# A routed layer worked in two tiles of eight batches, beside the small heads' last slots and the wide heads' first

## The chip, the cores and the metric

The kernel runs on one core of a Trainium2 chip. The metric is the device time of one execution in microseconds (us), and lower is better. The engines are named as the profile names them: PE multiplies matrices, PEld loads its weights, DVE, ACT and POOL work on vectors, and SP issues transfers. Each takes its instructions strictly in the order in which they are written; semaphores tie the engines together.

## What is computed

A two-layer decoder on x of shape 16 batches x 128 tokens x 128. Layer 0 is self-attention with a low-rank key and value, causal cross-attention with rotary positions (16 heads of 8 each), and a routed layer. Layer 1 is self-attention with 16 heads of 64, masked cross-attention and a gated recurrence. A layernorm follows each. The change concerns the routed layer and what stands on both sides of it:

```python
weights = (x @ router_w)[..., 0] + router_b[0]      # one per token
topv, topi = jax.lax.top_k(weights, k)              # k = 16 of 128
sel_mask = (weights > topv[:, -1][:, None])         # the best 15
sel_idx = jnp.sort(topi[:, :k - 1], axis=1)
x_sel, pos_sel = x[bidx, sel_idx], position_ids[bidx, sel_idx]
hn = rmsnorm(x_sel, ln1)
q, kk, v = rope(heads(hn @ wq), pos_sel), rope(heads(hn @ wk), pos_sel), heads(hn @ wv)
o = softmax(q @ kk / sqrt(hd) + m_sel) @ v @ wo     # 15 x 15 for each batch and head
x1 = x_sel + o
x2 = x1 + gelu(rmsnorm(x1, ln2) @ w1) @ w2          # 128 -> 512 -> 128
out = zeros_like(x).at[bidx, sel_idx].set(x2 * w_sel[..., None]) + x * (1 - sel_mask)[..., None]
x = layernorm(x + out)
```

## The kernel before

All of x lies in one on-chip buffer `X` (tokens on the partitions, 16 batches of 128 columns). Five functions run one after the other, each in a block of its own; between two blocks every engine meets the others at a barrier.

`small_head_attention` (named layer0) runs both small-head attentions as one software pipeline over 32 items, 16 batches times 2 attentions, in slots t = -8 to 39. In a slot every engine does one stage of several items: scores of one, values of an earlier one, projection and layernorm of one earlier still. From slot 32 on no scores are left, and the pipeline drains. The tail of each of the last 16 items ranks the tokens of its batch: PE makes the router's weights (L508), spreads them (L511), counts the larger ones by products with ones (L516), and takes out the 15 best tokens by a product with the 0/1 matrix `sel` (L522); L604 transposes the new batch for the next item's ranking. DVE does the residual sum (L757), the comparisons (L792 to L800), `sel` (L806) and the layernorm's moments (L783, L785). This chain goes batch by batch through slots 24 to 39.

`routed_ffn` then works on the 16 x 16 chosen rows as two tiles of 128 rows, both in every instruction: two tiles side by side on the columns. PE gathers (L960 to L983), and multiplies 15 times by a repeat matrix so that each chosen token's key, and later its value, stands beside all the rows of its batch (L1005, products of 128 by 256, eight PSUM banks in turn). DVE multiplies keys by queries (L1175), sums over the 8 columns of a head (through the helper at L1115), makes the softmax, multiplies the values by the weights (L1199) and adds the 15 of them (helper L1112, part on POOL). Then follow the output product (L1016), the first residual sum, an RMS norm whose power runs on POOL (L1102), the hidden product (L1027), GELU out of tanh (ACT L1073 and L1076, DVE L1234 to L1244), the second product (L1034), the scatter back to 16 batches (L1042, after a spread on DVE), and sum, moments and normalising of all 16 batches in four groups of four (L1270 to L1287, POOL L1106, ACT L1081).

`wide_head_attention` runs 16 batches in slots i = -3 to 18 with register loops in the middle. A DMA on SP's queue copies each batch of `X` to `xs` (L1330); PE transposes it (L1425), projects 16 heads of queries and keys in two halves (L1370), makes scores of 8 heads (L1343), transposes the probabilities (L1351), and multiplies values (L1361). DVE does the maximum (L1495), the subtraction (L1498), the sum (L1503), its inverse (L1507) and the keys' way out of PSUM (L1513); ACT the exponentials (L1434), the probabilities out of PSUM (L1439), queries (L1447), values (L1455) and outputs (L1461); POOL normalises (L1558). Scores and subtraction alternate strictly, since there is one pair of banks for the scores:

```python
                after(pe, sub_ready, 2 * b + u)                     # scores: behind the last subtraction
...
                after(dve, pt_done, 2 * b + u - 1)                  # subtraction: behind the transposes
                nc.vector.tensor_tensor(sb["P"][:, u, :, :], unit, bc(sb["mx"][:], 2, S), ALU.subtract)\
                    .then_inc(sub_ready, 1)
```

## Time and profile before

| what | value |
|---|---|
| median of 3 runs | 727.25 us (725.28 to 728.42) |
| profiled execution, its own time | 724.82 us |
| its span | 723.0 us |
| mean granted clock of PE | 0.92 of full |
| small heads until the drain's last slots | 0 to 221.4 us |
| end of the drain | 221.4 to 249.0 us |
| routed layer | 249.0 to 315.6 us |
| wide heads, fill | 315.6 to 352.05 us |
| wide heads, steady, to the end of the block | 352.05 to 560 us |
| layer 1's cross-attention and the recurrence | 560 to 723 us |

The profile is one execution. Rows of a timeline give start, duration, engine, line, operation, output and inputs, shape and count, and in brackets how long the engine sat idle before and what released it. PEclk 1.00 is 2.4 GHz and 0.50 is 1.2 GHz.

### The profile page before, as it was taken

Reading aid. Unit: us, or ns where it says so; the run is one execution under the profiler, and the core shown is the slowest. Engines: PE = TensorE matmul, PEld = TensorE weight load, DVE = VectorE, ACT = ScalarE, POOL = GpSimd, SP = SyncE. Lnnn points to the kernel's source line nnn. Section 1 sums busy time; section 2 is a strip of 40 time slices with the busy share of each in tenths; the row PEclk is TensorE's granted clock in tenths of the full one; section 3 lists DMA queues with packets and bytes.
Section 4 is the critical chain, followed back from the end, with each engine's and each line's share of the span. In section 5 each row is a group of like instructions: output and inputs, shape, how many; then the busy total and the mean of one; then the engine's idle time right before and its main releaser. Section 6 shows DMA issues by size and latency. Waiting matters only on the chain. (4 is left out here: it accounts for less than half of the span.)

```text
span 723.0 us, 19000 instructions
## 1 busy us (share of the span) xinstructions
PE 576.0 (80%) x7226; PEld 462.7 (64%) x7246; DVE 494.0 (68%) x1168; ACT 386.1 (53%) x806; POOL 293.5 (41%) x497
## 2 busy tenths in 40 slices
PE   1689889999997582647999999999995588998750
PEld 1467677777665471436878888888874366777640
DVE  5458887778885377547676777777773367887427
ACT  1478766556653020135766666667562456766523
POOL 1315566545433231012454454555554334453215
PEclk9999999999999596769999999999998569999985
DMA  4356654232110000000000000000000322211001
GB/s 133 96 160 176 177 142 94 50 82 54 46 39 2 1 0 0 0 12 8 5 5 8 4 4 7 4 4 4 1 1 1 87 52 69 67 46 40 1 1 59
DMA packets 43515, 31.50 MB, mean 44 GB/s; under 512 B 2992, under 2 KB 41648, under 8 KB 42800
## 3 DMA queue, kind: packets, MB, share of 16 engines
q1 hardware_dynamic: 43008, 30.18, 16.0%
q8 instruction: 50, 0.82, 0.5%
q10 hardware_dynamic: 432, 0.29, 0.2%
q14 instruction: 25, 0.20, 0.1%
HBM read 9.49 MB, written 1.05 MB: 15 GB/s over the span
## 5 line engine op out<-in xcount | busy, mean ns | idle before, releaser
L732 DVE TENSOR_REDUCE mx<-banks 128x8 f32<-128x1024 f32 x96 | 117.4, 1223 | 64.7 <-PE banks L419 64.4
L1558 POOL TENSOR_TENSOR P<-P,rinv 128x1024 f32<-128x1024 f32 x32 | 60.7, 1897 | 87.5 <-DVE rinv L1507 87.5
L1370 PE MATMUL banks<-xT,loaded_last 128*128 128x128 f32 x512 | 68.7, 286 | 0.4 <-ACT xT L1482 0.4
L1370 PEld LDWEIGHTS banks<-xT,loaded_last 128*128 128x128 f32 x512 | 63.4, 199 | 2.5 <-ACT xT L1482 0.7
L613 ACT ACTIVATE P<-banks 128x1024 f32<-128x1024 f32 x48 | 49.5, 1031 | 24.1 <-PE banks L437 24.0
L613 ACT ACTIVATE PT<-banks 128x1024 f32<-128x1024 f32 x48 | 49.3, 1028 | 23.7 <-PE banks L437 23.4
L838 POOL TENSOR_TENSOR ve<-mv,eps 128x1 f32<-128x1 f32 x48 | 9.2, 191 | 122.4 <-DVE mv L785 122.4
L1447 ACT ACTIVATE QW<-banks,d_qbs,d_qs 128x128 f32<-128x128 f32 x128 | 48.1, 460 | 18.2 <-PE banks L1370 18.2
L437 PE MATMUL banks<-big,minus 64*128 64x128 bf16 x768 | 56.4, 224 | 0.0
L1503 DVE TENSOR_REDUCE rsum<-P 128x8 f32<-128x1024 f32 x32 | 39.0, 1220 | 21.9 <-ACT P L1434 21.9
L1439 ACT ACTIVATE PT<-banks 128x1024 f32<-128x1024 f32 x32 | 32.8, 1025 | 37.0 <-PE banks L1351 37.0
L432 PE MATMUL banks<-KW 64*128 64x128 bf16 x544 | 41.0, 228 | 3.8 <-ACT PT L613 2.7
L1343 PE MATMUL banks<-KW,QW 64*128 64x128 f32 x512 | 37.2, 284 | 8.1 <-DVE P L1498 7.6
L1498 DVE TENSOR_TENSOR P<-banks,mx 128x1024 f32<-128x1024 f32 x32 | 39.2, 1225 | 6.2 <-PE banks L1351 5.6
L878 POOL TENSOR_TENSOR big<-big 128x512 f32<-128x512 f32 x24 | 27.8, 1160 | 31.9 <-ACT big L634 22.7
L1343 PEld LDWEIGHTS banks<-KW,QW 64*128 64x128 f32 x512 | 31.4, 187 | 14.2 <-issue 11.9
L886 POOL TENSOR_TENSOR big<-big 128x512 bf16<-128x512 f32 x24 | 27.8, 1158 | 29.0 <-ACT big L720 15.1
L1495 DVE TENSOR_REDUCE mx<-banks 128x8 f32<-128x1024 f32 x32 | 39.0, 1220 | 0.4 <-PE banks L1343 0.4
L437 PEld LDWEIGHTS banks<-big,minus 64*128 64x128 bf16 x768 | 39.0, 98 | 0.0
L690 ACT ACTIVATE big<-banks 128x128 bf16<-128x128 bf16 x48 | 13.3, 278 | 45.7 <-PE banks L595 45.6
L1434 ACT ACTIVATE P<-P 128x1024 f32<-128x1024 f32 x32 | 34.1, 1067 | 4.3 <-DVE P L1498 3.7
L1361 PE MATMUL banks<-PT,VW 128*64 128x128 f32 x512 | 35.0, 279 | 1.1 <-ACT OT L1461 1.1
(318 smaller groups left out, 1574.7 us busy)
## 6 DMA issues: line engine op xcount, KB each, us to landing
KW<-big SPq DMA_DIRECT2D x102, 128.0 KB, 2.6
VW<-big SPq DMA_DIRECT2D x42, 128.0 KB, 2.6
loaded_last<-in_last_dram SPq DMA_DIRECT2D x2, 768.0 KB, 5.0
loaded_late<-in_late_dram SPq DMA_DIRECT2D x1, 1026.0 KB, 5.5
loaded_late<-in_late_dram SPq DMA_DIRECT2D x1, 1025.5 KB, 5.7
ctx<-in_ctxT_dram SPq DMA_DIRECT2D x1, 1024.0 KB, 5.0
QW<-in_repeat_dram SPq DMA_DIRECT2D x1, 1024.0 KB, 5.7
kmask<-in_mask_BxS_ik_dram SPq DMA_DIRECT2D x1, 1024.0 KB, 5.4
```

The lines of the kernel that those rows point to most:

```text
L432: nc.tensor.matmul(T_ps[:, j, e * S:(e + 1) * S], st[rows, 4 * g + e, 1, cols], st[rows, 4 * g + e, 0, cols], start=not causal, stop=False ...
L437: last = nc.tensor.matmul(T_ps[:, j, e * S:(e + 1) * S], sb["minus"][rows, 4 * g + e, :], sb["mT"][rows, b % 2, :], start=False, stop=True ...
L613: nc.scalar.activation(probs[b % 2][:, u, :, :].rearrange("p h q -> p (h q)"), T_ps.rearrange("p a c -> p (a c)"), ACT.Exp).then_inc(exp_r ...
L732: nc.vector.tensor_reduce(sb["mx16"][:, :, 4 * g:4 * g + 4], S_ps.rearrange("p j (e k) -> p j e k", k=S), op=ALU.max, axis=AX.X).then_inc( ...
L1343: last = nc.tensor.matmul(S_ps[:, e, a * S:(a + 1) * S], sb["QW"][rows, p, HP * u + a, :], keys[rows, p, HP * u + a, :], start=True, stop= ...
L1361: last = nc.tensor.matmul(O_ps[e * HW:(e + 1) * HW, a * S:(a + 1) * S], values_sb[:, p, HP * u + a, e * HW:(e + 1) * HW], sb["PT"][:, u, H ...
L1370: last = nc.tensor.matmul(bank[:, e * S:(e + 1) * S], weight[:, pair * 128:(pair + 1) * 128], sb["xT"][:, q, :], start=True, stop=True)
L1447: last = nc.scalar.activation(sb["QW"][:, q, pair, :], (bank_a, bank_b)[c][:, e * S:(e + 1) * S], ACT.Identity, bias=sb["d_qbs"][:, pair:p ...
L1495: nc.vector.tensor_reduce(sb["mx"][:], unit, op=ALU.max, axis=AX.X).then_inc(max_ready, 1)
L1498: nc.vector.tensor_tensor(sb["P"][:, u, :, :], unit, bc(sb["mx"][:], 2, S), ALU.subtract)\
L1503: nc.vector.tensor_reduce(sb["rsum"][:, u, :], sb["P"][:, u, :, :], op=ALU.add, axis=AX.X)\
L1558: nc.gpsimd.tensor_tensor(sb["P"][:, u, :, :], sb["P"][:, u, :, :], bc(sb["rinv"][:, u, :], 2, S), ALU.mult).then_inc(p_ready, 1)
```

## The change

`routed_ffn` becomes a class `RoutedLayer` whose steps are methods called with a tile (0: batches 0 to 7, 1: batches 8 to 15). Every instruction handles one tile, half as wide as before. The steps are placed at the ends of other stages' slots:

- Tile 0, from the gather to the first residual sum, in the small heads' slots 32 to 39, since its eight batches have been ranked by then. Tile 1 starts when the last batch has been ranked.
- Between the two stages, the rest of tile 0 (hidden product to layernorm) alternates with tile 1's gather, keys, softmax and values.
- The rest of tile 1 lies in the wide heads' slots -1 to 4, which begin with the batches of tile 0: first sum in slot 0, GELU in 1, scatter in 2, layernorm in 2 to 4. It shares PSUM bank 7 with the wide heads' key projections, which wait for it in slots 0 to 3 (`late_bank_free`).

Small heads and wide heads share one block, so that two of the barriers go. The wide heads' loops are written out slot by slot, and PE transposes `X` itself; `xs` and its 16 transfers are gone.

```diff
+            if routes and t == N + 2:
+                layer.tensor(pe, 0, "keys", 0, 1)
...
+            if routes and t == N + 3:
+                layer.vector(dve, 0, "keys", 2, 3)
+                layer.vector(dve, 0, "shifted")
+            if routes and t == N + 4:
+                layer.vector(dve, 0, "sums")
+                layer.vector(dve, 0, "values", 0, 1)
...
-def routed_ffn(nc, ps_all, sb, X, late_loaded):
+class RoutedLayer:
...
+    def banks(self, tile, late):
+        at = (5, 6) if tile == 0 else (7, 7) if late else (0, 1)
+        return self.ps_all[:, at[0], :], self.ps_all[:, at[1], :]
...
+                js = self.PARTS[part]
                 for j in range(js.start, js.stop):
+                    last = nc.tensor.matmul((a, b)[part % 2][:, (j - js.start) * D:(j - js.start + 1) * D],
+                                            self.repeat[:, j, :], source, start=True, stop=True)
...
+    def late_bank_free(self, pe, slot):
+        if slot in (0, 1, 2, 3):
+            done = {0: "x1", 1: "hidden_sb1", 2: "y0", 3: "y1"}[slot]
+            pe.wait_ge(self.ev[1][done], self.nth[done])
...
         @block.tensor
         def _(pe):
-            pe.wait_ge(late_loaded, 16 * LATE_LOADS)
+        layer.tensor(pe, 1, "gather")
+        layer.tensor(pe, 0, "normed")
+        layer.tensor(pe, 0, "hidden")
+        layer.tensor(pe, 1, "mask")
+        layer.tensor(pe, 0, "biases")
+        layer.tensor(pe, 1, "keys", 0, 1)
+        layer.tensor(pe, 0, "second")
+        layer.tensor(pe, 1, "keys", 2)
+        layer.tensor(pe, 0, "scatter", 0, 1)
+        layer.tensor(pe, 1, "keys", 3)
...
-                    pe.wait_ge(x_loaded[p], (half + 2) * 16)
+                layer.normalised(pe, b)
-                    nc.tensor.transpose(bank_a[:, 0:S], xs[:, p, :], sb["ident"][:]).then_inc(xt_done, 1)
+                nc.tensor.transpose(bank_a[:, 0:S], X[:, b, :], sb["ident"][:]).then_inc(xt_done, 1)
...
+            if i == 1:
+                layer.scalar(act, 1, "tanhs")
...
+        layer.vector(dve, 1, "gather")
+        layer.vector(dve, 0, "normed")
+        layer.vector(dve, 1, "rotate")
+        layer.vector(dve, 0, "gate")
+        layer.vector(dve, 1, "keys", 0)
+        layer.vector(dve, 0, "gated")
+        layer.vector(dve, 1, "keys", 1)
+        layer.vector(dve, 0, "second sum")
+        layer.vector(dve, 1, "keys", 2)
+        layer.vector(dve, 0, "sum of 0")
+        layer.vector(dve, 0, "moments of 0")
...
+            if i == 1:
+                layer.vector(dve, 1, "gate")
...
+            if i == 1:
+                layer.vector(dve, 1, "gated")
+            if i == 2:
+                layer.vector(dve, 1, "moments of 0")
...
-        small_head_attention(nc, "layer0", banks, sb, X, [self0, cross0], later_loads=later_loads, late_loaded=late_loaded)
-        routed_ffn(nc, banks, sb, X, late_loaded)
-        wide_head_attention(nc, ps, sb, X, xs, late_loaded)
+        with ExitStack() as early, nc.Block() as block:
+            small_head_attention(nc, block, early, "layer0", banks, sb, X, [self0, cross0], later_loads=later_loads,
+                                 late_loaded=late_loaded, layer=layer)
+            wide_head_attention(nc, block, early, ps, sb, X, layer)
```

How the order moves is shown at three places. PE before, in the drain's slots 35 and 36: ranking products only (`wt` are a batch's router weights, `XG` the comparisons, `sel` the chosen tokens).

```order
L560 MATMUL banks<-loaded_second,ONT 128x128
L522 MATMUL banks<-sel,X 128x16 [waits layer0_rank_step,layer0_chosen_ready]
L604 MATMUL banks<-loaded_constants,X 128x128 [waits layer0_x_new]
L508 MATMUL banks<-loaded_late,xr 128x1 [waits layer0_rank_step,layer0_xr_ready,layer0_compared,layer0_weight_ready]
L511 MATMUL banks<-loaded_constants,wt 128x128 [waits layer0_weight_ready]
```

PE with the change, the same place (L532, L494, L576, L480, L483 are the five rows above).

```order
L532 MATMUL banks<-loaded_second,ONT 128x128
L494 MATMUL banks<-sel,X 128x16 [waits layer0_rank_step,layer0_chosen_ready]
L576 MATMUL banks<-loaded_constants,X 128x128 [waits layer0_x_new]
L1008 MATMUL banks<-roped,QW 128x128 [waits tile0_vector_events]
L1008 MATMUL banks<-roped,QW 128x128 x3
L1008 MATMUL banks<-roped,QW 128x128 [waits tile0_vector_events]
L1008 MATMUL banks<-roped,QW 128x128 x2
```

Seven of tile 0's 15 key products now stand behind the transposed batch and ahead of the next batch's ranking, in two parts, each behind a wait for DVE.

DVE before, in the wide heads' slot 1, from the subtraction of its second half on (L1513 brings keys out of PSUM, L1503 is the softmax's sum, L1495 the next half's maximum).

```order
L1498 TENSOR_TENSOR P<-banks,mx 128x1024 [waits wide_pt_done,wide_max_ready]
L1513 TENSOR_TENSOR KW<-banks,loaded_first 128x4x128 [waits wide_s_done,wide_k_done] x2
L1503 TENSOR_REDUCE rsum<-P 128x8 [waits wide_exp_ready]
L1507 RECIPROCAL rinv<-rsum 128x8 [waits wide_p_ready,wide_sum_ready]
L1495 TENSOR_REDUCE mx<-banks 128x8 [waits wide_sub_ready,wide_s_done]
```

DVE with the change, the same place (L1589, L1604, L1594, L1598 and L1586 are those five; `VW` holds tile 1's hidden layer).

```order
L1589 TENSOR_TENSOR P<-banks,mx 128x1024 [waits wide_pt_done,wide_max_ready]
L1257 SCALAR_TENSOR_TENSOR VW<-VW 128x256 [waits tile1_scalar_events] x2
L1262 SCALAR_TENSOR_TENSOR VW<-VW 128x256 [waits tile1_vector_events] x2
L1604 TENSOR_TENSOR KW<-banks,loaded_first 128x4x128 [waits wide_s_done,wide_k_done] x2
L1594 TENSOR_REDUCE rsum<-P 128x8 [waits wide_exp_ready]
L1598 RECIPROCAL rinv<-rsum 128x8 [waits wide_p_ready,wide_sum_ready]
L1268 SCALAR_TENSOR_TENSOR VW<-VW 128x256 [waits tile1_scalar_events] x2
L1586 TENSOR_REDUCE mx<-banks 128x8 [waits wide_sub_ready,wide_s_done]
```

Four instructions of the GELU stand ahead of the keys, and two more, which wait for ACT's tanh, ahead of the next maximum.

ACT with the change, in the same slot 1 (L1518 brings out outputs, L1512 values, L1496 probabilities; L1546 is the next batch transposed, L1491 the exponential); before, the same rows stood there without L1087.

```order
L1518 ACTIVATE OT<-banks 128x512 [waits wide_pv_done]
L1512 ACTIVATE VW<-banks 128x512 [waits wide_v_done] x2
L1496 ACTIVATE PT<-banks 128x1024 [waits wide_pv_done,wide_pt_done]
L1087 ACTIVATE VW<-VW 128x256 [waits tile1_vector_events] x2
L1546 ACTIVATE xT<-banks 128x128 [waits wide_v_done,wide_xt_done]
L1491 ACTIVATE P<-P 128x1024 [waits wide_sub_ready]
```

The two tanhs stand behind the values and probabilities of the running slot.

## Rows read from the trace of the kernel before

**Rows 1.** The page, part 1: busy time, share of the span, instructions.

```profile
PE 576.0 (80%) x7226; PEld 462.7 (64%) x7246; DVE 494.0 (68%) x1168; ACT 386.1 (53%) x806; POOL 293.5 (41%) x497
```

**Rows 2.** Busy time by stage: stretch, length, each engine, PEclk, DMA share, GB/s.

```profile
221.40:249.00 27.60, 16.51 (x176) 12.67 (x176) 10.90 (x56) 6.43 (x24) 7.79 (x23) 0.76 0.00 1
249.00:315.60 66.60, 34.84 (x146) 26.79 (x146) 46.32 (x112) 10.91 (x29) 14.27 (x12) 0.78 0.00 0
315.60:352.05 36.45, 29.36 (x245) 25.16 (x245) 21.22 (x24) 19.90 (x41) 8.42 (x6) 0.88 0.04 11
352.05:546.00 193.95, 188.47 (x1834) 161.43 (x1835) 142.84 (x236) 126.94 (x229) 97.75 (x140) 1.00 0.02 4
```

**Rows 3.** The same view in stretches of 3 us, for the granted clock.

```profile
230.00:233.00 3.00, 1.75 (x13) 1.38 (x13) 1.17 (x7) 0.55 (x4) 1.73 (x5) 1.00 0.00 0
236.00:239.00 3.00, 1.45 (x5) 0.89 (x5) 1.52 (x8) 0.18 (x2) 0.70 (x3) 0.50 0.00 0
254.00:257.00 3.00, 1.29 (x11) 1.00 (x9) 2.40 (x7) 2.86 (x11) 3.00 (x2) 1.00 0.00 0
320.00:323.00 3.00, 3.00 (x16) 3.00 (x16) 0.67 (x1) 1.51 (x4) 0.00 (x0) 0.50 0.00 0
```

**Rows 4.** Timeline of DVE in the drain: one slot's first, `sel`, and the last.

```profile
232.41 0.29 DVE L757 TENSOR_TENSOR Y<-banks,XB 128x128 f32<-128x128 f32 x1 [1.72 <-PE banks L560]
...
233.76 0.28 DVE L806 TENSOR_SCALAR sel<-loaded_constants,counts 128x16 f32<-128x16 f32 x1
...
247.45 0.29 DVE L806 TENSOR_SCALAR sel<-loaded_constants,counts 128x16 f32<-128x16 f32 x1
```

**Rows 5.** Timeline of the routed layer, all engines.

```profile
260.22 6.71 PE L1005 MATMUL banks<-roped,QW 128*128 128x256 f32 x30 [0.58 <-DVE roped L1112]
...
262.29 1.29 DVE L1175 TENSOR_TENSOR big<-banks,roped 128x512 f32<-128x512 f32 x2 [2.44 <-PE banks L1005]
263.61 1.22 DVE L1115 TENSOR_REDUCE att<-big 128x128 f32<-128x1024 f32 x1
...
275.62 4.29 DVE L1199 TENSOR_TENSOR big<-banks,att 128x1024 f32<-128x1024 f32 x4
...
279.94 3.26 DVE L1112 TENSOR_TENSOR big<-big 128x768 f32<-128x768 f32 x3
...
286.60 0.42 DVE L1112 TENSOR_TENSOR x<-banks,tokens 128x256 f32<-128x256 f32 x1 [2.48 <-PE banks L1016]
...
293.35 0.69 DVE L1234 SCALAR_TENSOR_TENSOR QW<-QW 128x512 f32<-128x512 f32 x1 [3.96 <-ACT QW L1073]
...
296.12 1.24 ACT L1076 ACTIVATE QW<-QW 128x512 f32<-128x512 f32 x2 [1.36 <-DVE QW L1239]
...
301.50 2.36 DVE L1112 TENSOR_TENSOR big<-x,slot_w 128x1024 f32<-128x1024 f32 x2
...
304.02 0.69 DVE L1270 TENSOR_TENSOR PT<-banks,P 128x512 f32<-128x512 f32 x1 [0.15 <-PE banks L1042]
...
304.74 0.87 DVE L1274 BATCH_NORM_STATS2 bn<-PT 128x6 f32<-128x128 f32 x4
...
312.80 2.36 DVE L1287 TENSOR_SCALAR X<-PT,mv,ln 128x128 f32<-128x128 f32 x8
```

**Rows 6.** Timeline of the wide heads' first slots, all engines.

```profile
317.70 0.45 PE L1425 MATMUL banks<-loaded_constants,xs 128*128 128x128 f32 x1 [11.21 <-DMA xs<-X]
...
318.51 6.66 PE L1370 MATMUL banks<-xT,loaded_last 128*128 128x128 f32 x32 [0.37 <-ACT xT L1482]
...
326.31 1.23 DVE L1495 TENSOR_REDUCE mx<-banks 128x8 f32<-128x1024 f32 x1 [0.41 <-PE banks L1343]
...
330.03 3.91 PE L1370 MATMUL banks<-xT,loaded_last 128*128 128x128 f32 x32
...
348.69 1.18 DVE L1495 TENSOR_REDUCE mx<-banks 128x8 f32<-128x1024 f32 x1
...
350.61 1.03 ACT L1439 ACTIVATE PT<-banks 128x1024 f32<-128x1024 f32 x1 [0.28 <-PE banks L1351]
```

More of the change, by code:

```diff
@@ L29 @@
 LEAD, LAG = 2, 2
-EDGE = 3
 LATE_LOADS = 7
@@ L50, in after @@
     eng.wait_ge(sem, count)
-def has(b, stages=1):
-    return not isinstance(b, int) or 0 <= b < B * stages
-def slots(eng, slot, stages=1):
-    for i in range(-EDGE, EDGE):
-        slot(i, i % 2, i // 2, 0)
-    for stage in range(stages):
-        with eng.Fori(0, (B - 2 * EDGE) // 2) as j:
-            for p in range(2):
-                slot(j * 2 + (B * stage + EDGE + p), (EDGE + p) % 2, j + (B * stage + EDGE + p) // 2, stage)
-        for i in range(B * (stage + 1) - EDGE, B * (stage + 1) + EDGE):
-            slot(i, i % 2, i // 2, stage)
-def one(t, i):
-    return t[:, bass.ds(i, 1), :].rearrange("p o d -> p (o d)")
 FIRST = [
@@ new lines, in slot @@
+            if routed(t - 8):
+                chosen_out(t - 8 - (N - B))
+            if has(t + 8) and even:
+                act.wait_ge(xt_done, (t + 8) // 2 + 1)
+                nc.scalar.activation(xT[:, (t + 8) // 2 % 3, :], xT_ps, ACT.Copy).then_inc(xt_ready, 1)
+            if has(t + 4) and even and roped(t + 4):
+                high_parts(t + 4)
+            if has(t + 3) and not even:
+                pair = (t + 3) // 2
+                act.wait_ge(rest_ready, pair + 1)
+                nc.scalar.activation(parts[:, pair % 2, 1:5:3, :], rest[:], ACT.Copy).then_inc(middle_ready, 1)
@@ L1203, in _ @@
+        if step == "attended":
             dve.wait_ge(ev["v3_prod"], nth["v3_prod"])
@@ new lines, in vector @@
+        if step in ("moments of 0", "moments of 1"):
+            c = int(step[-1])
+            dve.wait_ge(ev[f"y{c}"], nth[f"y{c}"])
+            first = tile * NB + 4 * c
+            for k in range(4):
+                nc.vector.bn_stats(sb["bn16"][:, first + k, :], self.y[:, 4 * c + k, :])
+            nc.vector.drain()
+            for k in range(4):
+                last = nc.vector.bn_aggr(sb["mv16"][:, first + k, :], sb["bn16"][:, first + k, :])
+            last.then_inc(ev[f"stats{c}"], 1)
+            dve.wait_ge(ev[f"stats{c}"], nth[f"stats{c}"])
+            nc.vector.tensor_scalar(sb["ve16"][:, self.batches(tile, c)], sb["mv16"][:, self.batches(tile, c), 1], LN_EPS, None,
+                                    ALU.add).then_inc(ev[f"var{c}"], 1)
```

2225 lines of the change are left out of this document (1160 added, 1065 removed), and 7 rows, old and new, of the table vector.

## The prediction

> **What bounds the kernel now.** I first read which engine is busy over the whole span: PE 576.0 of 723.0 us, DVE 494.0 [rows 1]. That share decides nothing here, since the change touches only the end of the drain, the routed layer and the wide heads' fill. So I cut the span by stages [rows 2]. In the drain (27.60 us) no engine is busy for more than 16.51 us and DVE for only 10.90: it is a chain that goes from engine to engine. In the routed layer (66.60 us) DVE has 46.32, PE 34.84: a chain whose longest links are DVE's. In the fill (36.45 us) PE has 29.36. In the steady stretch (193.95 us, 14 slots, 13.85 us each) PE's records cover 188.47, but they are drawn out by waiting inputs; DVE has 142.84, which leaves it 51.11 / 14 = 3.65 us of idle in a slot. The reader should see two things: the first stages have idle DVE time, and the steady slots have little of it.
>
> Then I read the clock, because the same matmuls have two prices here: 32 products of 128 by 128 take 6.66 us where the granted clock has just been 0.50 and 3.91 later at 1.00 [rows 6]. In the drain the clock falls from 1.00 (2.4 GHz) at 230 us to 0.50 (1.2 GHz) at 236 us, with PE busy for 1.75 and then 1.45 of 3 us; but at 254 us, with 1.29 busy, it is 1.00 [rows 3]. So a broken-up PE can have either level.
>
> My ruler is one event that both kernels have: DVE's first maximum of the wide heads, at 326.31 us [rows 6]. Everything before it is the gain, everything behind it the loss.
>
> **Part 1, tile 0 in the drain.** The ranking of batch 7 is done long before slot 32, so tile 0's gather can end at about 229.5 us, and then both chains share DVE. A tile costs about half of what both tiles cost before, plus a little for each instruction that is now half as wide. The keys of both tiles are 1.29 (products) and 1.22 (sums) for a part of four [rows 5]; for one tile that makes 0.65 and 0.65, and four parts, the last one shorter, about 5.2. With the softmax (1.15) the key steps are 2.7 in slot 34 and 3.65 in slot 35. Values are half of 4.29, 2.25; the additions half of 3.26 plus two small ones, 2.4 [rows 5]. Gather 1.8, rotation 2.65 and the softmax's sum 0.65 come from the same stage's smaller instructions, halved likewise. That is 16.1 us. The seven ranking steps 33 to 39, which today last 1.6 us (from 232.41 to the end of `sel`) and at the end 0.5 [rows 4], are 7.7. Since every key part waits for PE and PE's next ranking stands behind it in the queue, I let nothing of this overlap: 16.1 + 7.7 = 23.8 us of DVE. Passing between engines adds 9.3 (a ranking step's return through PE and ACT, some 1 to 1.3 us in seven slots, partly under DVE's new work). The drain would end at 229.5 + 23.8 + 9.3 = 262.6 at full clock, instead of 249.
>
> At 1.2 GHz 15 key products cost 15 x 0.12 = 1.8 more, and with the small ones around them 2.1; the values 1.4, the last slots 1.2. All of it low gives 271.1; I take +4.7, since today's drain is low from 236 us on [rows 3]: 267.3.
>
> **Part 2, between the stages.** DVE now does tile 1's gather to attended rows and tile 0's GELU to layernorm by turns, 55 instructions. Tile 1: gather 1.8, rotation 2.65, keys and softmax 6.05, sum and values 2.7, additions 2.4. Tile 0: norm 0.3, GELU 2.55 (six halves of 0.43), second sum 0.3 and spread 1.2 (half of 2.36), two groups of sum and moments at 0.69 + 0.87 + 0.55 = 2.1 each, shift 0.15, normalising four batches 1.2 (of 2.36 for eight) [rows 5]. With the wide heads' first keys out of PSUM (1.3) that is 26.8, and some 0.05 between one instruction and the next 2.8 more: 29.6. Waits that the turns don't cover I put at 5.4: the gather at the start (2), the first maximum behind scores (1), the rest at exponentials, powers and products. So the first maximum comes 35.0 us after the drain: 297.6 at full clock. At the low clock the gather, the hidden products and slot -1's projections cost 4.4 more. Taken: 267.3 + 35.0 + 4.4 = 306.7, **19.6 us earlier** than 326.31. Ends: 297.6 (28.7 earlier) and, with everything low and two hand-overs missed, 310.5 (15.8 earlier).
>
> The transfers of `X` and the barriers are in this sum: today PE sits 11.21 us until the first transfer has landed at 317.70, 2.5 us behind the layernorm's end at 315.16 [rows 5, 6]; both go. The loops written out gain nothing that I can see: no row of the steady stretch shows PE or DVE waiting at a turn, so I take 0 for the 14 slots (ends -1 and +1).
>
> **Part 3, tile 1 in the wide slots.** What is left of it needs 11.2 us of DVE, by the same halves: first sum and norm 1.3, GELU 2.55, second sum and spread 1.5, sums 1.4, moments 2.85, shift and normalising 1.35, rest 0.25. Slot by slot, with what queues behind it:
> - Slot 0: the key projection of batch 1 waits for tile 1's first sum, because it takes over that bank. Before, the same products kept DVE idle for 2.48 [rows 5]. Priced 3.3 with ACT's copies.
> - Slot 1: the hidden product and its copies (3.96 idle for two tiles [rows 5], 2.35 here), 1.7 of GELU ahead of the keys, and then the wait for tanh. The tanhs stand behind the probabilities on ACT, which end at 350.61 + 1.03 in the like place of a slot, while DVE's next maximum could start at 348.69 [rows 6]. Two tanhs of 0.37 (1.24 for two of twice the width [rows 5]) and the second product bring the maximum to 352.7: 4 us. Less what was idle, 7.4.
> - Slot 2: second sum and spread 1.5, scatter ahead of the output product, sum 0.7, moments 1.5, with the key projection waiting for the sum: 5.5.
> - Slot 3: 2.4. Slot 4: normalising 1.2, of which 0.8 counts.
>
> Sum 19.4. DVE's idle must absorb some, mostly at the residual sum, where it waits for the output product: 3 off. A low clock in slot 0 adds 0.8. Taken: **17.2 later**. Ends: 8.2 if all 11.2 us of DVE work find idle time (5 slots x 3.65 = 18.3 are there), 21.5 if none does and slots 0 to 2 run at the low clock.
>
> **Sum.** -19.6 + 17.2 = -2.4 us. The profiled execution took 724.82, 2.4 under the median of the runs, so 722.4 on its scale and **724.8 us** on the median's.
>
> **Rivals.**
> 1. PE stays at 2.4 GHz: tile 0's products fill the drain's gaps, as at 254 us, where 1.29 of 3 us sufficed for 1.00 [rows 3]. Then -28.7 + 16.4 = -12.3: 715. Against it: from 236 us on PE was at 0.50 with 1.45 busy [rows 3], and DVE's share per slot grows more than PE's.
> 2. The other side: the clock is low from the drain to slot 2, because PE's products come in bursts of 4 to 8 between waits for DVE, and the wide slots, held up at tile 1's waits, start cold. Then -15.8 + 21.5 = +5.7: 733. It decides where PE has 0.50 not only until 250 us but also in the middle and up to the first maxima; above 4.4 us of low-clock cost in part 2 and the full price in part 3 the change loses. For it: the seam has 0.50 with PE fully busy at 320 us [rows 3]. Against it: the middle now has two tiles' products to alternate. The Trainium skill, "TensorE: Matmul & The Clock Gate", section on HAM oscillation, says that a kernel whose short runs of matmuls alternate with waits drops to the low clock again at each wait and pays for warming up each time; by that rule the time is this rival's, 733. The trace agrees at 236 us (0.50) and not at 254 us (1.00 with less PE work) [rows 3].
> 3. Tile 1's DVE work fits into the wide slots' idle time: -19.6 + 8.2 = -11.4, 716. Against it: the steps stand where the keys and the next maximum queue behind them, not where DVE idles.
> 4. The change doesn't do what it says: queues that are served in order turn tile 0's steps into waits for the ranking, so nothing overlaps and the two tiles cost their 8 us of narrower instructions (54 by the sums above, against 46.32 [rows 2]): 735.
>
> **How the numbers follow.** My forecast 0.50 (its own range 719 to 730: 0.20 faster by over 0.5%, 0.26 within, 0.04 slower; 0.5% is 3.6 us, about what a measurement of this kernel can tell from no change). Rival 1: 0.15, faster. Rival 2: 0.23, 0.18 slower and 0.05 within. Rival 3: 0.08, 0.07 faster, 0.01 within. Rival 4: 0.04, 0.03 slower, 0.01 within. In all 0.42 faster, 0.33 the same, 0.25 slower. The range 713.5 to 734 takes in rivals 1 to 3 with their bounds.
>
> **What would show it.** In the changed kernel's profile: the last `sel` at 262 to 271 us (part 1); the first maximum of the wide heads at 303 to 310 (part 2); from it to the maximum at slot 4's start 15 to 20 us more than today, with DVE idle behind ACT's tanh in slot 1 (part 3); and from slot 5 on 13.85 us a slot. Wrong would be: PEclk 1.00 through the drain (rival 1), 0.50 in the middle (rival 2), slots 0 to 4 of under 16 us each (rival 3), or a drain that ends beyond 275.

## The result, and the profile after

The changed kernel takes 737.77 us (median of 13 runs, 730.74 to 740.11), the kernel before 727.25 (724.21 to 730.50, 13 runs): a ratio of 1.0137, 95% interval 1.0109 to 1.0165. It is slower by about 10 us, where I had forecast 724.8 and a range up to 734. The profiled execution has a span of 737.9 us, 14.9 more than that of before. Each table and timeline below is of one such execution.

The page and the busy time by stage of the changed kernel follow, cut at the drain's last `sel`, at the first maximum of the wide heads (my ruler), and around slot 5.

```profile
PE 588.1 (80%) x7296; PEld 478.1 (65%) x7316; DVE 506.0 (69%) x1206; ACT 386.5 (52%) x817; POOL 294.6 (40%) x501
```

```profile
221.40:267.35 45.95, 29.54 (x248) 26.12 (x242) 26.55 (x91) 9.89 (x37) 11.01 (x25) 0.71 0.00 1
267.35:309.86 42.51, 27.25 (x165) 23.67 (x165) 28.87 (x78) 8.51 (x26) 7.94 (x9) 0.75 0.00 1
309.86:404.50 94.64, 75.75 (x617) 63.03 (x617) 66.12 (x112) 46.95 (x92) 33.81 (x40) 0.89 0.00 1
404.50:418.65 14.15, 14.06 (x107) 12.74 (x108) 7.89 (x15) 7.10 (x14) 4.64 (x8) 0.77 0.01 2
418.65:560.80 142.15, 136.54 (x1329) 116.67 (x1328) 103.58 (x172) 92.03 (x165) 72.04 (x103) 1.00 0.01 2
```

Against [rows 2]: the drain is longer, the middle shorter, and the granted clock, which before was 1.00 from 352 us on, is now 0.89 over the first five wide slots and 0.77 in slot 5. DVE's timeline has the milestones (L819 `sel`, L1586 the maximum) and the instructions that matter below:

```profile
267.06 0.29 DVE L819 TENSOR_SCALAR sel<-loaded_constants,counts 128x16 f32<-128x16 f32 x1
...
294.06 2.10 DVE L1152 TENSOR_TENSOR att<-att,msel 128x240 f32<-128x240 f32 x1
...
309.86 1.22 DVE L1586 TENSOR_REDUCE mx<-banks 128x8 f32<-128x1024 f32 x1
...
317.51 1.45 DVE L1152 TENSOR_TENSOR sq<-x 128x128 f32<-128x128 f32 x1
...
343.30 0.76 DVE L1268 SCALAR_TENSOR_TENSOR VW<-VW 128x256 f32<-128x256 f32 x2 [3.49 <-ACT VW L1087]
...
349.23 2.87 DVE L1152 TENSOR_TENSOR big<-x,slot_w 128x1024 f32<-128x1024 f32 x1
357.17 0.29 DVE L1618 TENSOR_TENSOR Y<-banks,XB 128x128 f32<-128x128 f32 x1 [5.07 <-PE banks L1423]
...
366.95 0.77 DVE L1298 TENSOR_SCALAR ve<-mv 128x4 f32<-128x4 f32 x1
...
398.93 2.65 DVE L1309 TENSOR_SCALAR X<-big,mv,ln 128x128 f32<-128x128 f32 x4
```

The first maximum comes at 309.86 where before it came at 326.31 [rows 6]: 16.45 us are gained. From there to the last maximum 31.3 are lost. The next table has the lengths of the wide slots, from a batch's first maximum to the next batch's, in the kernel before, and what each of the kernels of this study adds to them. It stops at the last maximum, because the stretch behind it, which no edit touches, takes 183.0 us in one trace (e8) and 184.8 to 187.0 in the others. The drain and the middle differ by chance too: in the traces of the changed kernel, e1, e2, e3 and e5, whose edits all lie behind it, the first maximum comes at 308.92 to 310.33.

| kernel | first maximum | slot 0 | 1 | 2 | 3 | 4 | 5 | last maximum |
|---|---|---|---|---|---|---|---|---|
| before | 326.31 | 10.56 | 11.82 | 14.39 | 13.88 | 13.90 | 13.81 | 536.95 |
| changed | -16.45 | +4.94 | +6.80 | +9.72 | +3.72 | +2.37 | +2.88 | +14.83 |
| e1 | -15.98 | +4.94 | +6.69 | +9.29 | +3.73 | +0.11 | -0.15 | +9.45 |
| e2 | -16.98 | +4.93 | +6.79 | +7.13 | +3.71 | +4.01 | +1.43 | +11.86 |
| e3 | -17.39 | +3.20 | +4.77 | +10.22 | +3.72 | +2.37 | +1.44 | +9.17 |
| e4 | -19.28 | +4.93 | +6.78 | +9.71 | +3.72 | +2.38 | +2.86 | +11.93 |
| e5 | -16.97 | +3.20 | +6.68 | +9.30 | +3.72 | +2.37 | -0.15 | +8.98 |
| e6 | +6.14 | +1.60 | -0.41 | 0.00 | +0.09 | +0.08 | +0.15 | +8.48 |
| e7 | -19.25 | +4.94 | +2.61 | +4.58 | +1.82 | +1.66 | -0.15 | -2.97 |
| e8 | -25.81 | +4.94 | +2.43 | +4.58 | +1.81 | +0.11 | -0.15 | -11.25 |
| e9 | -25.67 | +3.20 | +2.44 | +4.58 | +1.81 | +0.11 | -0.15 | -12.84 |
| e10 | -4.29 | 0.00 | -0.01 | 0.00 | 0.00 | 0.00 | 0.00 | -4.29 |
| e11 | -25.40 | +4.28 | +1.28 | +4.29 | +1.79 | +1.74 | -0.15 | -11.33 |

Slot 5 holds no instruction of the routed layer, and yet the change makes it 2.88 longer. That was the first clue. PE's timeline in slot 2, at the start of slot 4, and in slot 5:

```profile
346.61 2.08 PE L1367 MATMUL banks<-KW,QW 64*128 64x128 f32 x16 [1.60 <-DVE P L1589]
...
352.15 2.07 PE L1039 MATMUL banks<-big,selT 128*128 128x512 f32 x2 [1.46 <-DVE big L1152]
354.01 3.11 PE L1423 MATMUL banks<-loaded_late,OT 128*128 128x128 f32 x16
...
388.32 1.16 PE L1367 MATMUL banks<-KW,QW 64*128 64x128 f32 x16 [2.06 <-DVE P L1589]
...
404.59 2.08 PE L1367 MATMUL banks<-KW,QW 64*128 64x128 f32 x16 [2.64 <-DVE P L1589]
406.60 2.07 PE L1394 MATMUL banks<-xT,loaded_last 128*128 128x128 f32 x8
408.47 3.19 PE L1423 MATMUL banks<-loaded_late,OT 128*128 128x128 f32 x16
```

Sixteen scores take 2.08 us, where in slot 4 and in the steady slots they take 1.16; ahead of slot 5's PE had stood for 2.64 us, waiting for DVE's subtraction. Ahead of slot 4's it had stood for 2.06 and the clock did not fall. The clock in stretches of 3 us says the same: slot 2, a steady slot, slot 5.

```profile
353.00:356.00 3.00, 3.00 (x12) 2.32 (x11) 0.00 (x0) 0.00 (x0) 0.00 (x0) 0.50 0.00 0
...
392.00:395.00 3.00, 3.00 (x30) 3.00 (x29) 2.46 (x5) 1.50 (x3) 1.46 (x3) 1.00 0.00 0
...
407.00:410.00 3.00, 3.00 (x16) 3.00 (x16) 0.02 (x1) 1.29 (x4) 1.90 (x1) 0.50 0.02 5
```

And POOL's timeline at the times at which DVE's instructions were long:

```profile
294.01 1.89 POOL L1135 CAST kmask<-kmask 128x2048 f32<-128x2048 int32 x1
...
316.92 1.90 POOL L1118 TENSOR_TENSOR big<-X,factor 128x1024 f32<-128x1024 f32 x1
...
349.12 1.90 POOL L1682 TENSOR_TENSOR P<-P,rinv 128x1024 f32<-128x1024 f32 x1 [7.32 <-DVE rinv L1598]
...
365.80 1.90 POOL L1682 TENSOR_TENSOR P<-P,rinv 128x1024 f32<-128x1024 f32 x1 [1.49 <-DVE rinv L1598]
...
399.09 1.90 POOL L1682 TENSOR_TENSOR P<-P,rinv 128x1024 f32<-128x1024 f32 x1 [1.26 <-DVE rinv L1598]
```

DVE's square at 317.51 ends at 318.96, POOL's scaling at 318.82; the addition at 294.06 ends at 296.16, POOL's conversion at 295.90. The spread at 349.23, which takes 1.22 by itself, ends 1.08 us behind POOL's instruction, and the small one at 366.95, 0.17 by itself, 0.02 behind it. So each looks as if it had started only when POOL's was nearly over, and then taken its own length.

So there are three theories. **A**: PE, held up by tile 1's waits, falls to 1.2 GHz in the wide slots. **B**: DVE's instructions that take their data from SBUF stand until POOL's running instruction ends. **C**, the prediction's: only DVE's added work and the waits in the queues count.

### The profile page after: what moved, and what is told of

Its sections match the earlier page's. It is cut to its first block and busy times, and to the rows that moved or that the text cites. A ratio compares the mean times of both kernels' runs of the same rounds, so it can differ in the third digit from the quotient of the medians.

```text
span 737.9 us, 18870 instructions
## 1 busy us (share of the span) xinstructions
PE 588.1 (80%) x7296; PEld 478.1 (65%) x7316; DVE 506.0 (69%) x1206; ACT 386.5 (52%) x817; POOL 294.6 (40%) x501
## 5 line engine op out<-in xcount | busy, mean ns | idle before, releaser
L1394 PE MATMUL banks<-xT,loaded_last 128*128 128x128 f32 x512 | 71.8, 293 | 5.2 <-DVE big L1152 1.7
L1394 PEld LDWEIGHTS banks<-xT,loaded_last 128*128 128x128 f32 x512 | 65.8, 205 | 8.2 <-issue 5.9
L1496 ACT ACTIVATE PT<-banks 128x1024 f32<-128x1024 f32 x32 | 32.8, 1025 | 48.2 <-PE banks L1375 48.2
L1594 DVE TENSOR_REDUCE rsum<-P 128x8 f32<-128x1024 f32 x32 | 39.0, 1220 | 21.9 <-ACT P L1491 21.9
L1367 PE MATMUL banks<-KW,QW 64*128 64x128 f32 x512 | 39.9, 298 | 14.9 <-DVE P L1589 14.3
L1367 PEld LDWEIGHTS banks<-KW,QW 64*128 64x128 f32 x512 | 34.0, 200 | 21.4 <-issue 21.2
L1589 DVE TENSOR_TENSOR P<-banks,mx 128x1024 f32<-128x1024 f32 x32 | 39.2, 1225 | 9.5 <-PE banks L1375 8.9
L404 PE MATMUL banks<-KW 64*128 64x128 bf16 x544 | 41.2, 228 | 3.6 <-ACT PT L603 2.5
L1491 ACT ACTIVATE P<-P 128x1024 f32<-128x1024 f32 x32 | 34.1, 1066 | 15.8 <-DVE P L1589 14.5
L1586 DVE TENSOR_REDUCE mx<-banks 128x8 f32<-128x1024 f32 x32 | 39.1, 1221 | 0.0
L391 PE MATMUL banks<-KW 64*128 64x128 bf16 x544 | 29.6, 234 | 8.1 <-DMA KW<-big 6.8
```

The lines of the kernel that those rows point to most:

```text
L404: nc.tensor.matmul(T_ps[:, j, e * S:(e + 1) * S], st[rows, 4 * g + e, 1, cols], st[rows, 4 * g + e, 0, cols], start=not causal, stop=False ...
L1367: last = nc.tensor.matmul(S_ps[:, e, a * S:(a + 1) * S], sb["QW"][rows, p, HP * u + a, :], keys[rows, p, HP * u + a, :], start=True, stop= ...
L1394: last = nc.tensor.matmul(bank[:, e * S:(e + 1) * S], weight[:, pair * 128:(pair + 1) * 128], sb["xT"][:, q, :], start=True, stop=True)
L1491: nc.scalar.activation(sb["P"][:, u, :, :], sb["P"][:, u, :, :], ACT.Exp).then_inc(exp_ready, 1)
L1586: nc.vector.tensor_reduce(sb["mx"][:], unit, op=ALU.max, axis=AX.X).then_inc(max_ready, 1)
L1594: nc.vector.tensor_reduce(sb["rsum"][:, u, :], sb["P"][:, u, :, :], op=ALU.add, axis=AX.X)\
```

## The experiments

All but e10 start from the changed kernel. A line of three dots in an edit stands for lines left out. The kernel before ran beside each (medians 727.47, 728.21 and 727.64 in the three sessions).

**e1: the last normalising one and two slots later, where POOL has nothing long.**

```diff
-            for k in range(4):
+            for k in parts or range(4):
...
+            if i == 5:
+                layer.vector(dve, 1, "normalise", 0, 1)
+            if i == 6:
+                layer.vector(dve, 1, "normalise", 2, 3)
             if has(i):
                 inverse_sums(i, 0)
...
-            if i == 4:
-                layer.vector(dve, 1, "normalise")
             if has(z):
                 dve.wait_ge(y2_ready, z + 1)
```

> The four normalising instructions of tile 1 (2.65 us at 398.93 in the changed kernel, of which 1.5 is standing still until POOL's 1.90 us instruction ends) move from the end of slot 4, two to the start of slot 5 and two to the start of slot 6, where DVE waits 0.87 us for ACT and POOL is idle. Theory A (PE's clock falls after DVE's delay and makes slot 5 long): slot 4 shorter by 2.4 us and slot 5 by 2.7, since PE's wait ahead of its scores falls under 2 us and the granted clock stays at 1.00 through 404 to 411; the span 4 to 5 us shorter, 733. Theory B (only the instruction that stands): 1.5 to 2.6 us shorter, slot 5 still 16.7 long. Theory C (nothing but DVE's work counts): under 1 us.

730.53 us, ratio 1.0048 (1.0028 to 1.0069). Slot 4 lost 2.26 of its extra, slot 5 all of it, 5.3 together, as A says; the timeline of DVE has two of the four instructions in 0.60 us.

```profile
402.29 0.60 DVE L1309 TENSOR_SCALAR X<-big,mv,ln 128x128 f32<-128x128 f32 x2
```

This doesn't part A from B fully, since both the standing and the low clock went. e5 does.

**e5: only more PE work.**

```diff
+                for _ in range(12 if i in (1, 4) else 0):
+                    nc.tensor.transpose(bank_a[:, 0:S], X[:, b, :], sb["ident"][:])
                 nc.tensor.transpose(bank_a[:, 0:S], X[:, b, :], sb["ident"][:]).then_inc(xt_done, 1)
```

> Twelve more transposes of the same batch into the same place, 1.5 us of PE work at full clock that nobody needs, at the end of slots 1 and 4. Nothing else changes; no wait is taken away. Theory A: PE is busy in the stretch ahead of its long wait, the clock at 404 to 411 us stays at 1.00 and slot 5 loses its 2.7 us of extra time; slot 2 may gain up to 2 us as well; in all 2 to 5 us shorter though PE does more. Theories B and C: the low clock is only a symptom, the span is the same or up to 3 us longer.

734.49 us, ratio 1.0093 (1.0062 to 1.0123). DVE's normalising still stands (first row), PE waits 1.34 in place of 2.64, and 16 scores and the output products have their full speed:

```profile
396.13 2.66 DVE L1309 TENSOR_SCALAR X<-big,mv,ln 128x128 f32<-128x128 f32 x4
```

```profile
401.79 1.16 PE L1367 MATMUL banks<-KW,QW 64*128 64x128 f32 x16 [1.34 <-DVE P L1591]
...
403.88 1.95 PE L1423 MATMUL banks<-loaded_late,OT 128*128 128x128 f32 x16
```

Slot 5 went from +2.88 to -0.15 while slot 4 kept its +2.37 to the hundredth. So 3.0 us of slot 5 are the clock and nothing else, and 2.4 of slot 4 are the four normalising instructions: 1.1 of work (tile 0's four take 1.11 at 296.96 us in the changed kernel) and 1.5 of standing. Theory A is shown for slot 5, and the other traces bear it out: in the four with a wait of 2.64 or 2.65 us ahead of slot 5's scores (the changed kernel, e2, e3, e4) the clock fell and the slot is 1.4 to 2.9 longer, in the other kernels with the change (waits of 0.34 to 1.34) it did not. The wait alone doesn't settle it, though: ahead of slot 4's scores PE stands for 2.0 to 2.1 us in every kernel with tile 1 in the wide slots, and the clock falls behind that in e2, e7 and e11 alone.

The filler in slot 1 hardly helped slot 2 (9.72 to 9.30): there PE waits again behind it. Slot 0 has 3.20 here and in e3, 4.94 in the changed kernel, although both edits lie behind it: in these two traces the clock is back at 1.00 from 317 us on, in the changed kernel's from 323.

**e2: the spread of slot 2 ahead of the softmax's sum.**

```diff
+            if i == 2:
+                layer.vector(dve, 1, "second sum")
             if has(i):
                 inverse_sums(i, 0)
-            if i == 2:
-                layer.vector(dve, 1, "second sum")
```

> Tile 1's second sum and spread move ahead of the softmax's sum of slot 2, so that the spread runs before POOL starts its normalising, not beside it. Theory B: the spread takes 1.22 us in place of 2.87, it starts some 2.5 us earlier, the scatter and the output product follow 4 us earlier, and slot 2, 9.7 us longer than in the kernel before, becomes 3 to 5 us shorter. Theory A adds that PE then waits less for the spread, so that part of 347 to 357 us may run at full clock: up to 6 us shorter. Theory C: the same 1.5 us of DVE work in front of the sum costs what it cost behind it, and slot 2 gains under 1.5 us.

732.27 us, ratio 1.0066 (1.0043 to 1.0088). The spread takes 1.22, as B says, but slot 2 gained only 2.6, more than theory C's 1.5 and under the 3 to 5 expected: the scatter still took 1.91 for two products, and DVE waited 5.29 us for the residual sum, in part since PE was still at 1.2 GHz.

```profile
346.13 1.22 DVE L1152 TENSOR_TENSOR big<-x,slot_w 128x1024 f32<-128x1024 f32 x1
...
354.01 0.29 DVE L1618 TENSOR_TENSOR Y<-banks,XB 128x128 f32<-128x128 f32 x1 [5.29 <-PE banks L1423]
```

Slots 4 and 5 together cost the same as before the move (5.44 against 5.25): here the clock fell in slot 4 too (0.60 from 386 to 389 us), which made it 1.6 longer, and in slot 5 it came back sooner, which made that 1.5 shorter.

**e3: ACT's tanhs ahead of the values.**

```diff
+            if i == 1:
+                layer.scalar(act, 1, "tanhs")
             if has(i):
                 values_out(i, p, 0)
...
-            if i == 1:
-                layer.scalar(act, 1, "tanhs")
```

> ACT's two tanhs in slot 1 move from behind the probabilities to ahead of the values. In the changed kernel DVE waits 3.49 us for them at 343.30. The queue theory of the prediction: the wait goes, slot 1 (6.8 us longer than in the kernel before) is 2.5 to 3.5 us shorter. Theory B (an instruction with two inputs of DVE's from SBUF stands until POOL's instruction ends): the two GELU instructions would now meet POOL's normalising of 1.90 us that starts with the same event, one of them stands some 1.9 us, and slot 1 gains only 1 to 1.7 us.

733.93 us, ratio 1.0098 (1.0063 to 1.0133). The wait of 3.49 went, and slot 1 gained 2.03, between the ranges of the two expectations and in neither. Slots 0 and 5 are shorter as well (by 1.74 and 1.44), but the edit did not touch them: in this trace the clock came back sooner. The new rows, DVE and POOL, show where the rest went: two instructions of 0.38 now take 2.41 beside POOL.

```profile
336.94 2.41 DVE L1268 SCALAR_TENSOR_TENSOR VW<-VW 128x256 f32<-128x256 f32 x2
```

```profile
337.10 1.96 POOL L1682 TENSOR_TENSOR P<-P,rinv 128x1024 f32<-128x1024 f32 x1 [6.57 <-DVE rinv L1598]
```

Of the wait taken away, 1.66 us went back into standing beside POOL. That is B, foreseen from the trace in kind; the size was missed.

**e4: POOL's order.**

```diff
-        layer.pool(pool, 0, "key mask")
         layer.pool(pool, 1, "early sum")
+        layer.pool(pool, 1, "scaled")
...
             if i == 0:
-                layer.pool(pool, 1, "scaled")
                 layer.pool(pool, 1, "rstd2")
+            if i == 8:
+                layer.pool(pool, 0, "key mask")
```

> POOL's conversion of the key mask (1.89 us, beside which DVE's 0.41 us addition of the mask took 2.10) moves to slot 8, and its scaling of tile 1 (1.90 us, beside which DVE's 0.28 us square took 1.45) moves ahead of the wide slots, behind POOL's early sum. Theory B: DVE's addition is 0.41 and the first maximum of the wide heads comes up to 1.7 us earlier; the square is 0.28 and slot 0 is 1.2 us shorter; in slot 8 the mask costs nothing or up to 1 us. Without theory B nothing moves by more than 0.3 us.

736.15 us, ratio 1.0113 (1.0068 to 1.0157). DVE's addition and its square have their own length again, and the first maximum comes 2.8 us earlier, more than the 1.7 expected. Of that, 0.8 are there at the drain's end already (266.54 against 267.35), which the edit does not touch; the middle is 2.0 shorter, 1.69 of it the addition:

```profile
292.98 0.41 DVE L1152 TENSOR_TENSOR att<-att,msel 128x240 f32<-128x240 f32 x1
...
307.03 1.22 DVE L1586 TENSOR_REDUCE mx<-banks 128x8 f32<-128x1024 f32 x1
...
314.68 0.29 DVE L1152 TENSOR_TENSOR sq<-x 128x128 f32<-128x128 f32 x1
```

But slot 0 stayed at +4.93, a miss for the 1.2 expected: behind the square DVE now waits for PE's key projections, 1.33 us where it had waited 0.18. An instruction that stands costs only where nothing slower is waited for behind it.

**e6: tile 1 apart.** All remaining steps of tile 1 run as one chain ahead of the wide slots (the lines for slots -1 to 4 moved there, in the same order; POOL's key mask behind them).

```diff
         layer.vector(dve, 1, "values", 0, 1, 2, 3)
+        layer.vector(dve, 1, "attended")
+        layer.vector(dve, 1, "first sum")
...
+        layer.vector(dve, 1, "moments of 1")
+        layer.vector(dve, 1, "normalise")
```

> One part undone: the whole of tile 1 runs ahead of the wide slots, as one chain, while tile 0 stays in the drain. The first maximum of the wide heads then comes later by tile 1's chain from the values to the layernorm. For both tiles together this chain took 31 us in the kernel before (284.2 to 315.2); for one I expect 18 to 22, less what the wide slots' first projections would have covered. If tile 1's place in the wide slots costs as much as the trace of the changed kernel shows (31 us in slots 0 to 5), this kernel is 8 to 13 us faster than the changed one, 725 to 730. If that cost is mainly something else (the written-out loops, code loading), the 13.97 us slots and the stretch at slots 2 and 5 stay, and it is as slow as the changed one or slower.

730.34 us, ratio 1.0046 (1.0025 to 1.0067): 22.6 us later at the first maximum than the changed kernel, and yet 6.4 less at the last. So the 31 us belong to tile 1's place in the wide slots; what stays is some 0.1 us a slot (0.85 from slot 6 to the end in the changed kernel, 0.82 to 0.85 in every kernel with the change). I take it for the written-out loops, but did not try it. It also shows tile 0 alone: with it in the drain and tile 1 in series the first maximum is 6.1 later than before. The drain ends 20.3 us later (267.99 against 247.74, [rows 4]) and the stretch from there to the first maximum is only 14.1 shorter. So the drain's idle DVE time was no room for tile 0. Its trace shows its steps and the ranking waiting for each other in the same queues; how much of the 20.3 that is, and how much the narrower instructions, no run parts (the low clock there is some 3 by e8, below). At the end of tile 1's chain the normalising stands beside POOL again, now beside the key mask (2.66 us for the four).

**e7: all moves together**, with two more: the GELU's last step behind the next half's subtraction, the sums with the scaled rows ahead of the residual sum.

```diff
             if i == 2:
-                layer.vector(dve, 1, "second sum")
+                layer.vector(dve, 1, "sum of 0")
+            if i == 3:
+                layer.vector(dve, 1, "sum of 1")
+                layer.vector(dve, 1, "shift")
             if has(z):
                 dve.wait_ge(out_done, z + 1)
...
             if has(n):
                 shift(n, 0)
+            if i == 1:
+                layer.vector(dve, 1, "gated")
```

> The moves of e1 (normalising later), e2 (spread earlier), e3 (tanhs earlier) and e4 (POOL's order) together, with two more: the GELU's last instruction behind the next half's subtraction, and tile 1's two sums with the scaled rows ahead of the residual sum, in place of behind it. If the costs add, the changed kernel's 14.8 us over the kernel before shrink by 5.4 (e1) + 2.6 (e2) + 3 (slot 1) + 2 (e4) + 1 = 14: about 724 to 727, as fast as the kernel before. If PE still falls to the low clock in slots 0 and 2, 3 to 5 us stay: 728 to 731.

718.74 us, ratio 0.9874 (0.9838 to 0.9910): 1.3% faster than the kernel before, better than expected. In slot 1 the last GELU step takes 0.75 and nothing waits for tanh; slots 0 to 5 add 15.5 in place of 30.4. In slot 2 the clock stays at 1.00, and the scatter and the output products, 2.07 and 3.11 us in the changed kernel, take 1.02 and 1.95 (second fence):

```profile
340.41 0.75 DVE L1268 SCALAR_TENSOR_TENSOR VW<-VW 128x256 f32<-128x256 f32 x2
```

```profile
344.12 1.02 PE L1039 MATMUL banks<-big,selT 128*128 128x512 f32 x2
344.98 1.95 PE L1424 MATMUL banks<-loaded_late,OT 128*128 128x128 f32 x16
```

**e8: e7, with PE's waits filled.**

```diff
+            if routes and t > N:
+                for _ in range({2: 12, 3: 12, 4: 20, 5: 10, 6: 24}.get(t - N, 0)):
+                    nc.tensor.transpose(banks[:, 0, 0:S], sb["ident"][:], sb["ident"][:])
             if routed(t - 8):
                 chosen(t - 8 - (N - B))
```

> e7 with useless transposes on PE where it waits for DVE: 10 to 24 of 0.12 us in each of the drain's slots 34 to 38, and 12, 24 and 24 between the stages. No wait is taken away. Theory A: PE stays at 2.4 GHz through 235 to 277 and 290 to 301 us, where the changed kernel has 0.50 to 0.8, and the key and value products, 15 x 0.12 us dearer four times, and the gathers are paid at full clock: the first maximum comes 5 to 8 us earlier than in e7, 718 to 722 in all. If the low clock in the drain is covered by DVE's work, or if the fillers stand in the way of the ranking: -1 to +4 us against e7.

710.51 us, ratio 0.9779 (0.9739 to 0.9819). The first maximum comes 6.6 us earlier than in e7: 3.1 in the drain, whose end lies at 265.9 to 268.0 us in the eight kernels with tiles and no filler there and at 263.4 to 264.2 in the three with, and 3.5 behind it. The stretches of 15 us, first of e7, then of e8:

```profile
236.00:251.00 15.00, 9.12 (x49) 8.58 (x49) 10.16 (x34) 1.52 (x7) 2.62 (x8) 0.72 0.00 0
251.00:266.00 15.00, 8.55 (x48) 8.24 (x48) 7.81 (x22) 0.75 (x5) 3.12 (x2) 0.74 0.01 2
266.00:281.00 15.00, 11.67 (x57) 10.51 (x58) 7.43 (x27) 3.17 (x12) 1.91 (x4) 0.58 0.00 0
```

```profile
236.00:251.00 15.00, 12.26 (x93) 11.79 (x93) 9.73 (x32) 1.28 (x7) 2.60 (x8) 0.85 0.00 1
251.00:266.00 15.00, 11.42 (x92) 10.45 (x93) 9.46 (x28) 1.59 (x10) 3.18 (x3) 0.95 0.01 2
266.00:281.00 15.00, 10.96 (x79) 9.65 (x77) 10.80 (x29) 2.34 (x9) 2.70 (x5) 0.94 0.00 0
```

**e9: 30 more at the end of slot -1.**

```diff
             if i == -1:
+                filler(14)
                 layer.tensor(pe, 1, "attended")
+                filler(16)
```

> e8 with 30 more useless transposes on PE, 14 ahead of and 16 behind tile 1's transposed attended rows at the end of slot -1, where PE waits some 2 us twice. Theory A: the clock stays at 1.00 through 300 to 312 us, where e8 still has 0.50 to 0.77, and slot 0, 4.9 us longer than in the kernel before in the changed kernel, in e7 and in e8, becomes 2 to 3.5 us shorter: 707 to 709. If slot 0's length comes from the wait for tile 1's first sum alone, it stays within 0.5 us.

710.78 us, ratio 0.9767 (0.9751 to 0.9784): the time of a whole run is no other than e8's. Slot 0 gained 1.74, a little under the 2 to 3.5 expected. From 303 to 312 us the granted clock is 1.00 in e9 (first row) and 0.50 in e8 (second row), and the 24 projections of slot 0 take 2.94 us in e9 (third row) where they took 5.21 in the changed kernel (last row). So 1.7 of slot 0's 4.9 are the clock, and 3.2 the waits for tile 1, close to the 3.3 of the prediction.

```profile
303.00:312.00 9.00, 6.17 (x64) 5.77 (x66) 6.18 (x11) 4.33 (x11) 2.45 (x2) 1.00 0.00 0
```

```profile
303.00:312.00 9.00, 8.33 (x44) 7.84 (x45) 5.37 (x9) 2.73 (x7) 2.45 (x2) 0.50 0.01 2
```

```profile
308.31 2.94 PE L1404 MATMUL banks<-xT,loaded_last 128*128 128x128 f32 x24 [2.57 <-DVE x L1155]
```

```profile
317.53 5.21 PE L1394 MATMUL banks<-xT,loaded_last 128*128 128x128 f32 x24 [0.54 <-DVE x L1152]
```

**e10, the control: the kernel before, filled likewise.** One of the six places:

```diff
             last.then_inc(ev["projected"], 1)
+            filler(22, banks[2][:, 384:512])
             pe.wait_ge(ev["x1n"], nth["x1n"])
```

> The control: the kernel before, with its own order and barriers, and useless transposes where its PE waits: 6 in each of the drain's slots 33 to 38, then 58, 22, 24, 12 and 70 in the routed layer. In the trace of the kernel before the low clock lies at 236 to 251, 278 to 293 and 311 to 323 us; at the full clock the gather (1.48 for two products, twice), the hidden products (3.52) and the first 16 projections (3.79) would cost half, and the drain's slots 0.5 us less each. Theory A expects the first maximum of the wide heads 6 to 9 us earlier, 718 to 721. Then most of what e8 has over e7 could be had without the change, and what the tiles themselves bring is the difference to e9. If these products are off the path, 0 to 2 us.

722.12 us, ratio 0.9937 (0.9919 to 0.9955). The first maximum comes 4.3 us earlier, where I expected 6 to 9. In the routed layer the clock rose from 0.78 [rows 2] to 0.98 (below); in the drain the fillers did nothing (0.75, and the last `sel` 0.8 us later). So of e9's 17 us under the kernel before some 4 to 5 could be had without tiles, and about 11 (722.12 - 710.78) come from the change once its steps are well placed. No run parts these 11: the barriers and the transfers of `X` that the change takes away are in them, and the control's drain, with 6 transposes a slot against e8's 10 to 24, stayed at the low clock.

```profile
221.40:249.00 27.60, 22.57 (x213) 18.69 (x212) 10.64 (x55) 6.12 (x23) 7.75 (x23) 0.75 0.00 1
249.00:315.60 66.60, 51.11 (x338) 44.05 (x338) 47.90 (x112) 11.37 (x31) 14.95 (x12) 0.98 0.01 3
```

**e11: e9, with the transposes ahead of the key projection in slots 1 to 3.**

```diff
+                if i in (1, 2, 3):
+                    transpose_probs(r, 1)
                 layer.late_bank_free(pe, i)
                 project(sb["d_k"], n, q, 0, bank_c, k_done)
-            if has(r):
+            if has(r) and i not in (1, 2, 3):
                 transpose_probs(r, 1)
```

> e9 with one more move on PE: in slots 1 to 3 the probabilities of the last half are transposed ahead of the key projection that waits for tile 1's bank. In e7 DVE's subtraction of slot 1 waits 3.06 us for these transposes, which stand behind PE's wait for ACT's two copies of the hidden layer. The queue theory: 1 to 2 us less in slot 1, up to 0.5 in slots 2 and 3. Otherwise nothing, since the keys are as late as the transposes were.

710.99 us, ratio 0.9771 (0.9754 to 0.9788). Slot 1 gained 1.16 as the queue theory says: the subtraction waits 0.59, not 3.06. Slots 0 and 4 lost 1.1 and 1.6, and the sum is the same. The clock fell in both: e11 has 0.72 from 308 to 311 us and 0.54 from 368 to 371 (second fence), where e9 has 1.00 throughout. Why it fell here and not there, no run shows.

```profile
322.64 1.23 DVE L1605 TENSOR_TENSOR P<-banks,mx 128x1024 f32<-128x1024 f32 x1 [0.59 <-PE banks L1385]
```

```profile
368.00:371.00 3.00, 3.00 (x16) 3.00 (x16) 0.23 (x2) 2.17 (x7) 1.89 (x1) 0.54 0.02 5
```

## Why the prediction was wrong

- **Part 1 was right in kind, and its number in part by luck.** The drain was to end at 267.3 us; its last `sel` ends at 267.35. But the low clock that I added there, 4.7, is 3.1 by e8 against e7 (the last `sel` ends at 263.4 and 266.5), and the 262.6 at full clock were at least 0.8 short (263.4 to 264.2 in e8, e9 and e11). The two errors cancel.
- **Part 2 was right in kind and 3.2 us short**: first maximum at 309.86, forecast 306.7. From the drain's end I had 35.0 at full clock and 4.4 for the low one; e8 takes 37.1, and e7 3.5 more. The other 2.0 are the difference between e4's middle and that of the changed kernel: POOL's work between the stages was costed at nothing, without a look at what DVE does beside it, and DVE's mask addition stood beside the key mask.
- **Part 3 is the step that failed**: "Taken: 17.2 later", with an upper end of 21.5; measured 31.3. By slots I had 4.1 (with the low clock), 7.4, 5.5, 2.4, 0.8 and nothing in slot 5, less 3 that DVE's idle time was to absorb; measured are 4.94, 6.80, 9.72, 3.72, 2.37 and 2.88, and 0.85 behind them. The waits in the queues were priced about right: slot 1 at 7.4 (6.8), slot 0 at 3.3 (3.2 without the clock), and the 3.49 of waiting for tanh was named with its place. Three terms were wrong. The 3 us of absorption did not come: no slot but 1 is under its price. The low clock was put at 0.8 in slot 0 alone; it came in slots 0, 2 and 5, 1.7 and 3.0 us in slots 0 and 5, and in slot 2 some 2.2, an estimate from the scatter and the output products there (2.07 + 3.11 us, against 1.02 + 1.95 in e7). And standing beside POOL was not priced at all: 1.65 in slot 2, 1.5 in slot 4, 0.6 in each of slots 2 and 3 (the instruction at 366.95 and its like), and 1.2 in slot 0 that nobody waited for. By this, slots 2 and 4 without clock and standing are 5.3 and 0.9, close to the 5.5 and 0.8 forecast.
- **Rival 2** had the mechanism, the clock, and its sign was there: 0.50 in the middle too, from 251 us, still in the drain, to 275, and from 293 to 299. Its -15.8 is near the 16.45 gained; but it called the clock over at slot 2, and its 21.5 for the wide slots is 9.8 short. What I overlooked is that a slot can fall although none of the change is in it, because an earlier one held PE up: slot 5 is 13.81 us long before and 16.69 after. The rule of the Trainium skill that I weighed there ("TensorE: Matmul & The Clock Gate", section on HAM oscillation) agrees with the trace at 404 us and with e5, which changed nothing but PE's work, and not at 388 us, where PE had waited 2.06 and stayed at 1.00.
- **Rival 1** did not happen by itself; e8's fillers made it happen (0.92 and 0.95 in its drain and middle), and 300.5 at the first maximum is near the 297.6 of that rival.
- **Rival 3** is refuted in the changed kernel, where only slot 0 stays under 16 us, and partly true in e7: with the steps placed where DVE waited anyway, slots 0 to 5 cost 15.5, still above that rival's 8.2.
- **Rival 4**, that the drain only serialises, has its point in e6: tile 0 in the drain gains nothing by itself.
- **The written-out loops** cost at most the 0.85 us from slot 6 on, within the 1 that I had allowed.

## What to carry to other kernels

Work moved into the gaps of a running pipeline is paid for by whoever queues behind it, so price each moved step with its neighbours: what stands behind it on its engine, what POOL runs beside it, and whether PE stands for it, since its clock may fall then. Put a step where its engine waited anyway, ahead of the event that starts POOL's long instruction; here the same instructions in other places turned +1.4% into -1.3%. And read the granted clock again behind the change: a stage that the change does not touch can be slower.
